# GpSimd issues the gathers of three chunks ahead before each chunk's scatters

## The chip, the cores and the metric

The kernel runs on one core of one Trainium2 chip. The metric is the device time of one execution in microseconds (us). The core has five engines that run side by side: TensorE (PE, its weight loads PEld), VectorE (DVE), ScalarE (ACT), GpSimd (POOL) and SyncE (SP). Each runs its own instructions in the order in which they are written and waits for the others by semaphores. GpSimd also issues the indirect DMAs, which gather or scatter rows by a list of indices.

## The reference

Four graph layers follow each other over 100000 nodes of 64 features and 50000 edges. The change lies in the last one, an attention over the edges that enter a node:

```
h_src = feat[src]
h_dst = feat[dst]
hc = jnp.tanh(jnp.concatenate([h_src, h_dst], axis=-1) @ W_attn.T + b_attn)
e = hc @ w_out
m = jax.ops.segment_max(e, dst, num_segments=N)
ex = jnp.exp(e - m[dst])
denom = jax.ops.segment_sum(ex, dst, num_segments=N)
alpha = ex / denom[dst]
z = jax.ops.segment_sum(alpha[:, None] * h_src, dst, num_segments=N)
x = x + z
```

Here `feat` is the layer normalisation of x with negative values set to zero. Edges are sorted by `dst`, so each node's edges stand side by side.

## The kernel before

Each layer is one or more passes over the edges. The last attention is `layer3()`, one pass. The edges lie as 128 partitions by 392 steps, and a chunk is T = 8 of these steps on all partitions, so there are CH = 49 chunks, taken from the last edges to the first. Tiles come in two copies, by even and odd chunks; the profile prints them without the `3`, as `a_g`, `a_y` and so on, and `at(0, i)` is chunk i.

For each chunk c the work is this. SyncE loads five blocks (x0, p0, half of g). GpSimd gathers the other half of `g[c.k]`: eight indirect DMAs of 128 rows from `sum2b` (`get`, line 810 in the helper `gather`). VectorE's `front(c)` waits for all of it, adds it up into `x` (L2633, L2634), spreads the node's row over its edges (L2637, L1556) and centres it (L1561, L1562). `back(c)` makes the normalised rows `h` (L1044, L2663, L2666). TensorE turns them and multiplies them by the weights, ScalarE takes tanh. `grade(c)` makes scores and the arguments of the exponentials (L2646 to L2656). `total(c)` runs the weighted sums backwards over the eight steps (L2679) and makes the chunk's result `y[c.k]` (L2683 to L2686). GpSimd's `put(c)` then scatters `y[c.k]` into `out`: eight indirect DMAs (L821 in the helper `scatter_valid`).

VectorE's order is `skewed` with lag 0: after a beginning with front and back of chunk 0 it does front(c+1), grade(c), back(c+1), total(c) for c = 0, 1, 2 and so on. The first four of these steps are written out, the next run in a loop of two steps a turn, and grade and total of chunk 48 follow at the end.

GpSimd's order is the loop of 52 turns that the change touches. Its waits are: `get(i)` for `g_used` of chunk i-2 (set behind L2634 of that chunk), and `put(c)` for `y_ready` of chunk c (set behind L2686). VectorE waits for `gathered` ahead of L2633 and for `scattered` of chunk c-2 ahead of L2685. After the pass, `carry_state()` mends the rows of `out` that lie across partitions; all engines meet before it begins.

Of the kernel before, what the change touches and what calls it, by code (L numbers as in the profile page):

```python
# [51 lines left out]
def at(i, k):  # L52
    return Chunk(i + k // 2, k % 2)
# [17 lines left out]
def ready(eng, sems, c, each=1):  # L71

    hold(eng, sems[c.k], (c.half + 1) * each)


def free(eng, sems, c, each=1):

    if not (isinstance(c.half, int) and c.half == 0):
        hold(eng, sems[c.k], c.half * each)
# [145 lines left out]
def build(nc, A, out):  # L225
# [3 lines left out]
    CH = STEPS // T  # L229
# [29 lines left out]
    with top:  # L259
# [549 lines left out]
        def gather(pool, tile, dram_t, idx):  # L809
            return pool.indirect_dma_start(out=tile, out_offset=None, in_=dram_t,  # L810
                                           in_offset=bass.IndirectOffsetOnAxis(ap=idx, axis=0))
# [7 lines left out]
        def scatter_valid(pool, dram_t, idx, tile):  # L819

            return pool.indirect_dma_start(out=dram_t, out_offset=bass.IndirectOffsetOnAxis(ap=idx, axis=0),  # L821
                                           in_=tile, in_offset=None,
                                           bounds_check=dram_t.shape[0] - 1, oob_is_err=False)
# [1644 lines left out]
        def layer3():  # L2468
            ctx = ExitStack()
            W = D + 2  # L2470
            with ctx:
# [39 lines left out]
                @block.sync  # L2511
                def _(sp):
                    def loads(c):
                        free(sp, x_used, c)
                        for to_tile, of in ((x0[c.k][:, 0:T, :], x2s), (x0[c.k][:, T:2 * T, :], x2d),
                                            (p0[c.k][:, 0:T, :], p3s), (p0[c.k][:, T:2 * T, :], p3d),
                                            (g[c.k][:, T:2 * T, :], sum2b)):
                            sp.dma_start(to_tile, behind_cols(rows(of), c)).then_inc(x_in[c.k], 16)

                    def early(c):  # L2520
                        ready(sp, x_ready, c)
                        sp.dma_start(behind_cols(rows(x3d), c), b[c.k][:, :, :]).then_inc(x_out[c.k], 16)

                    def late(c):
                        ready(sp, s_ready, c)
                        sp.dma_start(behind_cols(rows(state3), c), s[c.k][:, :, :]).then_inc(s_out[c.k], 16)

                    streamed(sp, CH, loads, early, late)
                    for k in range(2):
                        n = CH // 2 + (1 - k)  # L2530
                        sp.wait_ge(x_out[k], 16 * n)
                        sp.wait_ge(s_out[k], 16 * n)

                @block.gpsimd
                def _(pool):


                    for to_tile, of in ((seed, x2d), (seed2, p3d), (extra, sum2b)):
                        gather(pool, to_tile[:, :], of, seed_idx[:, :]).then_inc(seeded, 16)

                    def get(c):
                        free(pool, g_used, c)
                        for t in range(T):
                            e = (CH - 1 - c.index) * T + t
                            gather(pool, g[c.k][:, t, :], sum2b, last_i[:, e:e + 1]).then_inc(gathered[c.k], 16)

                    def put(c):
                        ready(pool, y_ready, c)
                        for t in range(T):
                            e = (CH - 1 - c.index) * T + t  # L2550
                            scatter_valid(pool, out, out_i[:, e:e + 1], y[c.k][:, t, :]).then_inc(scattered[c.k], 16)
                    for i in range(CH + 3):
                        if i >= 3:
                            put(at(0, i - 3))
                        if i < CH:
                            get(at(0, i))
                    for k in range(2):
                        pool.wait_ge(scattered[k], 16 * T * (CH // 2 + (1 - k)))

# [270 lines left out]
```

## Time and profile before

| | us |
|---|---|
| median of three runs | 6570.31 |
| lowest and highest of them | 6550.56, 6584.87 |
| the profiled execution | 6593.7 |
| its span | 6591.6 |
| VectorE busy | 4696.4 (71%) |
| GpSimd busy | 3210.1 (49%) |
| TensorE busy | 3790.9 (58%) |

The busy times are over all passes. The pass that is changed begins near 5466 us of the span and ends near 6567 us; outside of it nothing is changed. The profiled execution is 23.4 us above the median, so its rows give lengths and distances, and sums are made against its own 6593.7 us.

### The profile page before, as it was taken

Reading aid. Unit: us, or ns where it says so; the run is one execution under the profiler, and the core shown is the slowest. Engines: PE = TensorE matmul, PEld = TensorE weight load, DVE = VectorE, ACT = ScalarE, POOL = GpSimd, SP = SyncE. Lnnn points to the kernel's source line nnn. Section 1 sums busy time; section 2 is a strip of 40 time slices with the busy share of each in tenths; the row PEclk is TensorE's granted clock in tenths of the full one; section 3 lists DMA queues with packets and bytes.
Section 4 is the critical chain, followed back from the end, with each engine's and each line's share of the span. In section 5 each row is a group of like instructions: output and inputs, shape, how many; then the busy total and the mean of one; then the engine's idle time right before and its main releaser. Section 6 shows DMA issues by size and latency. Waiting matters only on the chain. (4 is left out here: it accounts for less than half of the span.)

```text
span 6591.6 us, 81676 instructions
## 1 busy us (share of the span) xinstructions
PE 3790.9 (58%) x20495; PEld 3049.1 (46%) x20495; DVE 4696.4 (71%) x9739; ACT 1894.0 (29%) x3835; POOL 3210.1 (49%) x3169
## 2 busy tenths in 40 slices
PE   6425532226874997896000788886999992232322
PEld 3212222223333997896000666665899991222221
DVE  9868856655555888886887688885665556777776
ACT  0013321111111333332233233332333332333332
POOL 7424457767774434441000544443444426777776
PEclk8756655555565667766555689887888775555555
DMA  2136643338895444442122777774988863434342
GB/s 54 32 96 190 188 113 77 77 68 126 139 138 109 102 102 102 102 106 52 61 91 83 134 149 155 157 148 102 228 212 203 207 170 101 110 99 110 99 109 61
DMA packets 569127, 784.54 MB, mean 119 GB/s; under 512 B 242049, under 2 KB 260949, under 8 KB 569046
## 3 DMA queue, kind: packets, MB, share of 16 engines
q1 hardware_dynamic: 463390, 682.90, 30.8%
q0 software_dynamic: 100960, 99.77, 20.7%
q10 hardware_dynamic: 4696, 1.07, 0.1%
q14 instruction: 64, 0.52, 0.0%
q8 instruction: 17, 0.28, 0.0%
HBM read 426.48 MB, written 361.09 MB: 119 GB/s over the span
## 5 line engine op out<-in xcount | busy, mean ns | idle before, releaser
L810 POOL DMA_INDIRECT a_g<-sum0b,last_i x392 | 401.6, 1025 | 547.4 <-DVEq L1743 437.9
L810 POOL DMA_INDIRECT rb_g<-sum2a,last_i x392 | 393.1, 1003 | 428.0 <-DVEq L2322 306.7
L810 POOL DMA_INDIRECT ra_g<-act,last_i x392 | 375.2, 957 | 439.8 <-DVEq L2322 329.9
L821 POOL DMA_INDIRECT out<-a_y,out_i x392 | 434.9, 1109 | 165.1 <-issue 136.3
L1794 PE MATMUL a_m_ps<-wrel,a_by_rel 128*128 128x64 f32 x3136 | 510.3, 344 | 0.0
L1794 PEld LDWEIGHTS a_m_ps<-wrel,a_by_rel 128*128 128x128 f32 x3136 | 504.7, 258 | 0.0
L2601 PE MATMUL a_t_ps<-ident,a_h 128*128 128x128 f32 x392 | 96.5, 428 | 691.7 <-DVEq L2669 691.7
L810 POOL DMA_INDIRECT cb_g<-sum0a,last_i x392 | 406.8, 1038 | 155.5 <-issue 136.8
L1794 PE MATMUL rb_m_ps<-wrel,rb_by_rel 128*128 128x64 f32 x3136 | 472.7, 328 | 0.0
L1794 PEld LDWEIGHTS rb_m_ps<-wrel,rb_by_rel 128*128 128x128 f32 x3136 | 471.6, 244 | 0.2
L810 POOL DMA_INDIRECT ca_g<-x_info,src_i x392 | 377.1, 962 | 160.2 <-issue 113.6
L810 POOL DMA_INDIRECT a_g<-sum2b,last_i x392 | 383.0, 977 | 119.4 <-issue 119.4
L2601 PEld LDWEIGHTS a_t_ps<-ident,a_h 128*128 128x128 f32 x392 | 76.9, 224 | 735.5 <-DVEq L2669 735.5
L1794 PE MATMUL ra_m_ps<-wrel,ra_by_rel 128*128 128x64 f32 x3136 | 368.6, 280 | 0.0
L1794 PEld LDWEIGHTS ra_m_ps<-wrel,ra_by_rel 128*128 128x128 f32 x3136 | 367.2, 198 | 0.0
L810 POOL DMA_INDIRECT nf_got<-in_x,idx_j x196 | 221.3, 1129 | 278.1 <-DMA xd<-nf_got 194.5
L1161 PE MATMUL nf_z_ps<-nf_ht,wblock 128*128 128x512 f32 x196 | 182.4, 1086 | 238.1 <-ACT nf_ht L1138 238.1
L1788 DVE SCALAR_TENSOR_TENSOR rb_by_rel<-rb_types,relid,rb_hst 128x1024 f32<-128x1024 bf16 x196 | 241.9, 1296 | 97.1 <-ACT rb_hdt L2205 97.1
L815 POOL DMA_INDIRECT lead<-raw,lead_idx x1 | 1.0, 1012 | 609.1 <-DVE c_extra L1476 609.1
L1040 ACT ACTIVATE a_sq<-a_xc 128x1024 f32<-128x1024 f32 x98 | 103.6, 1057 | 648.0 <-DVE a_xc L1562 648.0
L1320 PE MATMUL ca_t_ps<-ident,ca_h 128*128 128x128 f32 x196 | 54.7, 435 | 380.3 <-DVE ca_h L1385 380.3
L388 PE MATMUL c_t_ps<-ident,turn 128*128 128x128 f32 x2 | 0.9, 475 | 472.4 <-DVEq L378 472.4
(590 smaller groups left out, 10766.4 us busy)
## 6 DMA issues: line engine op xcount, KB each, us to landing
x_info<-nf_x SPq DMA_DIRECT2D x48, 528.0 KB
z_nodes<-nf_z SPq DMA_DIRECT2D x49, 512.0 KB, 3.1
rb_nz<-z_nodes SPq DMA_DIRECT2D x49, 512.0 KB
nf_x<-in_x SPq DMA_DIRECT2D x48, 512.0 KB
cb_nx<-in_x SPq DMA_DIRECT2D x48, 512.0 KB
x_kept<-cb_ny SPq DMA_DIRECT2D x48, 512.0 KB
rb_nx<-x_kept SPq DMA_DIRECT2D x48, 512.0 KB, 5.7
out<-rb_ny SPq DMA_DIRECT2D x48, 512.0 KB, 4.0
```

The source lines that it names most:

```text
L388: nc.tensor.transpose(result[:, 0:P], turn[:, :], ident[:, :]).then_inc(turned, 1)
L810: return pool.indirect_dma_start(out=tile, out_offset=None, in_=dram_t, in_offset=bass.IndirectOffsetOnAxis(ap=idx, axis=0))
L815: return pool.indirect_dma_start(out=tile, out_offset=None, in_=dram_t, in_offset=bass.IndirectOffsetOnAxis(ap=idx, axis=0), bounds_check= ...
L821: return pool.indirect_dma_start(out=dram_t, out_offset=bass.IndirectOffsetOnAxis(ap=idx, axis=0), in_=tile, in_offset=None, bounds_check= ...
L1040: nc.scalar.activation(sq, x, ACT.Square).then_inc(squared[c.k], 1)
L1161: last = nc.tensor.matmul(z_ps[c.k][:, j * 512:(j + 1) * 512], wblock[:, ROOT1, :], ht[c.k][:, j * 512:(j + 1) * 512], start=True, stop=True)
L1320: last = nc.tensor.transpose(t_ps[c.k][:, j * P:(j + 1) * P], h[c.k][:, 2 * j:2 * j + 2, :].rearrange("p t d -> p (t d)"), ident[:, :])
L1788: st.mark(dve.scalar_tensor_tensor(by_rel[:, rr, :], types[:, :], relid[:, rr:rr + 1], turned[:, :], ALU.is_equal, ALU.mult))
L1794: last = nc.tensor.matmul(m_ps[:, t * D:(t + 1) * D], by_rel[:, rr, t * P:(t + 1) * P], wrel[:, which, rr, :], start=(rr == 0), stop=(rr = ...
L2601: last = nc.tensor.transpose(t_ps[:, t * P:(t + 1) * P], h[c.k][:, t, :, :].rearrange("p a d -> p (a d)"), ident[:, :])
```

## The change

In each turn of GpSimd's loop in `layer3()` the two calls change places. In turn i the eight gathers of chunk i are issued first and the eight scatters of chunk i-3 after them. Nothing else in the kernel is changed, and the waits inside `get` and `put` move with them.

```diff
                     for i in range(CH + 3):
+                        if i < CH:
+                            get(at(0, i))
                         if i >= 3:
                             put(at(0, i - 3))
-                        if i < CH:
-                            get(at(0, i))
```

GpSimd's instructions at the beginning of the pass, before (-) and now (+). `a_g<-sum2b` is a gather into g, `out<-a_y` a scatter of y, and the last number counts equal rows in a row:

```order
 L810 DMA seed<-p3d,seed_idx 128x64
 L810 DMA a_extra<-sum2b,seed_idx 128x64
-L810 DMA a_g<-sum2b,last_i 128x64 x24
+L810 DMA a_g<-sum2b,last_i 128x64 x32
 L821 DMA out<-a_y,out_i 100000x64 x8
 L810 DMA a_g<-sum2b,last_i 128x64 x8
```

The gathers of four chunks instead of three now stand ahead of the first scatters, and from there on eights alternate in both kernels: behind the scatters of chunk c came the gathers of chunk c+3, now those of chunk c+4.

GpSimd's instructions at the end of the pass:

```order
 L821 DMA out<-a_y,out_i 100000x64 x8
 L810 DMA a_g<-sum2b,last_i 128x64 x8
-L821 DMA out<-a_y,out_i 100000x64 x8
-L810 DMA a_g<-sum2b,last_i 128x64 x8
-L821 DMA out<-a_y,out_i 100000x64 x24
+L821 DMA out<-a_y,out_i 100000x64 x32
 L2471 UNCONDITIONAL_BRANCH
 L279 ISA
```

The gathers of the last chunk stood ahead of three sets of scatters and now stand ahead of four. The orders of TensorE, VectorE, ScalarE and SyncE are word for word the same.

## Rows read from the trace of the kernel before

**Rows 1.** The page's first line.

```profile
span 6591.6 us, 81676 instructions
```

**Rows 2.** Waits, 5480 to 6560: engine, line, waited for, us in total, times, longest.

```profile
POOL out L821 <- issue: 134.8, 384, 0.7
...
DVE a_x L2633 <- DMA a_g<-sum2b,last_i: 79.3, 47, 4.6
...
POOL out L821 <- DVEq L2687: 28.7, 3, 14.5
```

**Rows 3.** Timeline, pass's start: start, length, engine, line, operation, idle before.

```profile
5489.76 1.23 DVE L2633 TENSOR_TENSOR a_x<-a_x,a_p 128x1024 f32<-128x1024 f32 x1 [0.22 <-DMA a_g<-sum2b,last_i]
...
5509.34 0.20 DVE L2626 COPY a_cur<-slots 128x64 f32<-128x64 f32 x1
5509.57 1.22 DVE L2633 TENSOR_TENSOR a_x<-a_x,a_p 128x1024 f32<-128x1024 f32 x1
5510.09 1.60 POOL L821 DMA_INDIRECT out<-a_y,out_i  x1 [14.49 <-DVEq L2687]
...
5532.10 1.02 POOL L821 DMA_INDIRECT out<-a_y,out_i  x1 [0.30 <-issue]
...
5534.02 1.23 DVE L2633 TENSOR_TENSOR a_x<-a_x,a_p 128x1024 f32<-128x1024 f32 x1 [4.60 <-DMA a_g<-sum2b,last_i]
```

**Rows 4.** Timeline, a middle chunk, VectorE and GpSimd.

```profile
6013.90 0.94 POOL L810 DMA_INDIRECT a_g<-sum2b,last_i  x1 [0.31 <-issue]
...
6015.45 0.20 DVE L2626 COPY a_cur<-slots 128x64 f32 x1 [0.82 <-DVE a_y L2686]
6015.52 1.02 POOL L821 DMA_INDIRECT out<-a_y,out_i  x1 [0.67 <-issue]
...
6017.01 1.23 DVE L2633 TENSOR_TENSOR a_x<-a_x,a_p 128x1024 f32<-128x1024 f32 x1 [1.36 <-DMA a_g<-sum2b,last_i]
...
6024.40 1.22 DVE L1562 SCALAR_TENSOR_TENSOR a_xc<-a_mean,a_x 128x1024 f32<-128x1024 f32 x1
6024.58 1.89 POOL L821 DMA_INDIRECT out<-a_y,out_i  x1 [0.30 <-issue]
...
6035.77 0.94 POOL L810 DMA_INDIRECT a_g<-sum2b,last_i  x1 [0.30 <-issue]
6035.85 0.69 DVE L2686 TENSOR_TENSOR a_y<-a_y,a_x 128x512 f32<-128x512 f32 x1
6036.97 0.20 DVE L2626 COPY a_cur<-slots 128x64 f32 x1 [0.42 <-DVE a_y L2686]
6037.44 1.02 POOL L821 DMA_INDIRECT out<-a_y,out_i  x1 [0.73 <-issue]
...
6038.94 1.23 DVE L2633 TENSOR_TENSOR a_x<-a_x,a_p 128x1024 f32<-128x1024 f32 x1 [1.77 <-DMA a_g<-sum2b,last_i]
```

**Rows 5.** Timeline, two places where GpSimd starts inside a VectorE instruction.

```profile
5483.63 1.27 DVE L1562 SCALAR_TENSOR_TENSOR a_xc<-a_mean,a_x 128x1024 f32<-128x1024 f32 x1
5483.64 0.94 POOL L810 DMA_INDIRECT a_g<-sum2b,last_i  x1 [0.30 <-issue]
...
5578.44 1.22 DVE L2633 TENSOR_TENSOR a_x<-a_x,a_p 128x1024 f32<-128x1024 f32 x1 [2.13 <-DMA a_g<-sum2b,last_i]
5579.12 1.41 POOL L821 DMA_INDIRECT out<-a_y,out_i  x1 [0.30 <-issue]
...
5585.98 1.93 POOL L821 DMA_INDIRECT out<-a_y,out_i  x1 [0.30 <-issue]
```

**Rows 6.** Timeline, the pass's end.

```profile
6522.82 1.23 DVE L2633 TENSOR_TENSOR a_x<-a_x,a_p 128x1024 f32<-128x1024 f32 x1 [1.75 <-DMA a_g<-sum2b,last_i]
...
6543.11 0.98 POOL L821 DMA_INDIRECT out<-a_y,out_i  x1 [10.82 <-DVEq L2687]
...
6554.98 0.69 DVE L2686 TENSOR_TENSOR a_y<-a_y,a_x 128x512 f32<-128x512 f32 x1
6556.53 0.98 POOL L821 DMA_INDIRECT out<-a_y,out_i  x1 [3.41 <-DVEq L2687]
```

## The prediction

> **What bounds the kernel now.** I read the page first [rows 1]: the span is 6591.6 us and the execution took 6593.7 us by the result, so 2.1 us lie around it. The change touches GpSimd's order in one pass, so I went to the waits of that stretch [rows 2]. VectorE waited 79.3 us there for gathered rows, 47 times. GpSimd's waits for VectorE show as only three, 28.7 us in all; everything else stands under "issue". That label misleads, and the timeline of one middle chunk tells why [rows 4].
>
> I call "step c" what VectorE does from one L2633 to the next: front(c+1), grade(c), back(c+1), total(c). The middle step runs from 6017.01 to 6038.94, 21.93 us. VectorE's own work ends with y at 6036.54 (L2686, 35.85 + 0.69), that is 19.53 after L2633 began. Then come 0.42 or 0.82 us ahead of L2626 (the two halves of the loop), its 0.20 and, without a wait, 0.03 (5509.34 and 5509.57 are such a pair [rows 3]). So VectorE alone would take 19.53 + 0.62 + 0.23 = 20.38 us a chunk, and 19.8 in the first steps, which are written out (5489.76 to 5509.57). What is above that is the wait for the gathers: they end at 6014.84 and L2633 starts 2.17 later.
>
> GpSimd in the same chunk: the scatters begin at 6015.52 and the next ones at 6037.44, 21.92 us. A free scatter takes 0.98 [rows 6] and a free gather 0.94, each with 0.30 in front, so sixteen need 8 x 1.28 + 8 x 1.24 = 20.2 us. Three things fill the rest. The first scatter has 0.67 in front of it, not 0.30. The last scatter takes 1.89, not 0.98. Small delays make up the other 0.5.
>
> The 0.67 is the wait for y. The y of one chunk ends at 6036.54, the scatter starts at 6037.44: 0.90. At the pass's end, where the wait is plain, the lag is the same: y of the last chunk ends at 6555.67 and its scatter starts at 6556.53, 0.86 [rows 6]. So GpSimd does wait for y once per chunk, and VectorE waits for the gathers behind those scatters. It is a ring over two chunks: scatters and gathers 21.2, landing 2.2, step 19.5, signal 0.9, together 43.8, half of it 21.9.
>
> The 1.89 is a hold-up by VectorE. That scatter starts at 6024.58, 0.18 into L1562 (6024.40 to 6025.62), and ends at 6026.47, 0.85 after L1562 has ended. The same rule shows elsewhere [rows 5]: a scatter at 5579.12, inside L2633 (5578.44 to 5579.66), ends at 5580.53, 0.87 after it. A gather that begins within 0.01 of L1562's start takes its plain 0.94. So a GpSimd DMA that starts well inside a long two-input VectorE instruction ends 0.86 after that instruction. The Trainium skill (GPSIMD Engine Reference, 1. Specifications) says that GpSimd shares its SBUF interfaces with VectorE and contends with instructions that have two SBUF inputs. It gives this change a result that the order alone would not: by the order alone the gain would be some 76 us, with this contention some 20, as worked out below.
>
> **The change, part by part.** No instruction is added or removed. The eight gathers of chunk i stand ahead of the eight scatters of chunk i-3. What the gathers wait for (L2634 of chunk i-2, set free early in step i-3) is long met; what the scatters wait for, y, is now met one set of gathers later. Queued behind a waiting gather are now the scatters; they lose nothing, since that wait is over before y is made. SP, ScalarE and TensorE keep their orders.
>
> 1. *The first idle time.* GpSimd sat idle 14.49 us until 5510.09 [rows 3]. Chunk 3's gathers (10.0 us) now go there. VectorE then finds them landed and starts at 5509.57 + 19.8 = 5529.4 what it started at 5534.02: 4.6 us gained.
>
> 2. *The lead.* Behind chunk 0's scatters, which still start at 5510.09, stand chunk 4's gathers; they take the place of chunk 3's, end at 5531.8 (5532.10 less the 0.30 ahead of it) and land at 5534.0. VectorE wants them at 5509.57 + 2 x 19.8 = 5549.2. So GpSimd is 15.2 us ahead, and VectorE runs without gather waits until that is used up. GpSimd's time per chunk in this stretch: 5510.09 to 5532.10 is one round of eight scatters and eight gathers, next to a VectorE that mostly ran free, and it took 22.0 us, 1.8 of it hold-ups. I take this value, because the same engines slide past each other there. The ends are 21.5 (the middle chunk's 21.92 without its 0.37 of waiting for y) and 22.6, an estimate: nine two-input instructions of 1.22 or 0.69 us in a step, hit at random, hold a start by 0.15, so sixteen by 2.4. The lead shrinks by 22.0 - 20.38 = 1.6 per chunk and lasts 15.2 / 1.6 = 9.5 chunks. Before, each cost (6522.82 - 5534.02) / 45 = 21.97; now 20.38: 1.59 saved. 9.5 x 1.59 = 15 us; with the ends, 11 to 21.
>
> 3. *The steady state.* Then VectorE again waits for each landing, and the wait for y is gone, since y is an earlier chunk's. One would book 0.37 x 36 = 13 us for that. I book nothing. Count from L2633's start, 0. The gathers ended at -2.17 and the scatters now begin at -1.87, 0.37 earlier. The third starts near +0.7, inside L2633 (0 to 1.22), and so ends at 1.22 + 0.86 = 2.08. Five more starts follow: the fourth at 2.38, the eighth at 2.38 + 4 x 1.29 = 7.54 (the seven intervals from 6015.52 to 6024.58 are 9.06, 1.29 each). L1562 runs from 7.39 to 8.62, so the eighth is held and ends at 9.47. In the middle chunk it ended at 6026.47 - 6017.01 = 9.46. From there everything is as before, the next gathers end at 19.70, land at 21.87, and the period stays 21.9. The pair in [rows 5] has done it already: a third scatter held by L2633 (1.41) and, in the same chunk, the eighth at 5585.98, 0.15 into L1562, with 1.93.
>
> 4. *The end.* Gathers end earlier, but the last step, the last y and the scatter 0.86 behind it stay tied to VectorE. After the last gathers GpSimd has three sets of scatters, then a fourth that waits for y: 11.6 + 10.8 + 10.3 = 32.7 us, while y is ready 35.1 after these gathers (6555.67 - 6520.6). It still waits, 3 us before, about 2 to 3 now. The 10.82 of idle time [rows 6] is filled and gives nothing.
>
> Sum: 4.6 + 15 = 20 us, so 6593.7 - 20 = 6573.7 for a profiled execution like this one. That execution lies 23.4 above the median of 6570.3; against the median the forecast is 6550. The ends 16 and 26 give 6544 to 6554.
>
> **The rivals.**
> *A. The eighth scatter slips ahead of L1562.* It starts 0.15 into it by my count; the closest start that was surely free is within 0.01. If it begins some 0.1 earlier it is free and 0.91 a chunk is gone: GpSimd then takes near 21.2, the lead lasts 15.2 / 0.8 = 19 chunks at 1.59, the other 26 gain 0.75: 4.6 + 30 + 20 = 55 us, 6515. If no hold-up came at all, VectorE would bound the pass: 4.6 + 45 x 1.59 = 76, 6494. For it: 0.1 us decides. Against it: both eighth scatters shown were held at 0.15 and 0.18.
> *B. The lead is lost at once.* If the sliding stretch holds GpSimd at most phases, only the first 4.6 us and a few steps remain: 5 to 10 us, 6563. For it: the 1.60 scatter at 5510.09 is such a hold. Against: the whole round took just 22.0.
> *C. Slower.* Scatters now follow the last gather after 0.30, not 0.67, and may delay its landing, on which every step waits. Over 36 steady chunks the gain of 20 is spent when landing takes 0.56 more than 2.2; with 1 us more it is 16 us slower, 6586, with 1.5 us 34, 6604. Against: at 5531.8 scatters did follow at once (5532.10), and L2633 started 2.2 after.
> *D. A new wait for free y buffers.* total(c) needs the scatters of c-2, which now end about 11.6 after the gathers and are wanted at 20: 6 us of room after a landing of 2.2. It stays hidden.
>
> **How the numbers follow.** The forecast has 0.65, A 0.17, B 0.12, C with D 0.06. A measurement of this kernel tells about 0.5%, 33 us, from no change: faster is below 6537.5, slower above 6603. Faster takes all of A and a part of the forecast for its spread and that of the runs (the three shown lie 34 us apart): 0.27. Slower takes part of C: 0.03. The rest is 0.70. The range goes from within A, 6508, to no gain, 6572.
>
> **What would show it.** Right: the idle 14.49 shrinks to about 4; L2633 of chunk 3 starts at 5529 with no wait; some ten steps of 19.8 to 20.6; then steps of 21.9 with the wait for gathers back at 1.3 to 1.8 and eighth scatters of 1.9, while third scatters of 1.3 appear; VectorE's wait for gathers falls from 79 to about 58. Wrong: eighth scatters at 0.98 late in the pass (A), waits back from the fifth chunk (B), landings over 2.7 after the last gather (C), or an idle time ahead of L2685 (D).

## The result

| | us |
|---|---|
| median before, 6 runs | 6574.14 (6547.31 to 6584.87) |
| median with the change, 6 runs | 6506.66 (6495.95 to 6521.61) |
| ratio | 0.9906, 95% interval 0.9879 to 0.9933 |
| forecast | 6550.0, range 6508 to 6572 |
| profiled execution: span before, after | 6591.6, 6511.0 |

The kernel is 0.9% faster, 62 us by the ratio, where 20 us were forecast. The median of 6506.7 lies just below the range; by the ratio, 0.9906 of the 6570.3 that the forecast started from is 6508.6. The sign was right; the size was not, and neither was the rhythm that the pass settles in. The forecast's own sum, with its ends, gave a gain of 16 to 26 us. The range reached down to 6508 only because it took in a part of rival A, so that the measured time comes so near to it is luck as far as the forecast's own mechanism goes.

The pass itself, from its first L2633 to the end of its last scatter, can be read to a tenth of a us. Before (start, length, engine, line, operation, idle before):

```profile
5476.24 1.22 DVE L2633 TENSOR_TENSOR a_x<-a_x,a_p 128x1024 f32<-128x1024 f32 x1 [6.38 <-DMA a_g<-sum2b,last_i]
...
6565.53 0.98 POOL L821 DMA_INDIRECT out<-a_y,out_i  x1 [0.30 <-issue]
```

After:

```profile
5454.28 1.23 DVE L2633 TENSOR_TENSOR a_x<-a_x,a_p 128x1024 f32<-128x1024 f32 x1 [6.84 <-DMA a_g<-sum2b,last_i]
...
6485.01 0.98 POOL L821 DMA_INDIRECT out<-a_y,out_i  x1 [0.30 <-issue]
```

That is 6566.5 - 5476.2 = 1090.3 us before and 6486.0 - 5454.3 = 1031.7 us after, 58.6 us less. This length is the measure of all experiments below. The rest of the span, where all instructions are the same, was 5501.3 us and 5479.3 us in these two executions and lay between 5466 and 5520 us in the eleven others, so single times differ by about as much as the effects do. The pass repeats far better: two profiled executions of the changed kernel gave 1031.7 and 1031.9 (`after_again` below). For each other kernel it is read from one profiled execution.

Waits in the pass after the change (engine, line, waited for, us in total, times, longest):

```profile
POOL out L821 <- issue: 118.5, 389, 0.3
...
DVE a_x L2633 <- DVE a_cur L2626: 16.7, 44, 0.7
POOL out L821 <- DVEq L2687: 16.0, 3, 8.2
...
DVE a_x L2633 <- DMA a_g<-sum2b,last_i: 6.8, 1, 6.8
```

VectorE waited 79.3 us for gathered rows before [rows 2] and now 6.8 us, once, for the first chunk. The 16.7 us ahead of L2633 are no wait for data: they follow L2626 in every step of the loop. GpSimd waits for y three times, 16.0 us.

The pass's start, which answers to [rows 3]:

```profile
5487.53 1.23 DVE L2633 TENSOR_TENSOR a_x<-a_x,a_p 128x1024 f32<-128x1024 f32 x1
5488.05 1.60 POOL L821 DMA_INDIRECT out<-a_y,out_i  x1 [4.40 <-DVEq L2687]
...
5507.41 1.23 DVE L2633 TENSOR_TENSOR a_x<-a_x,a_p 128x1024 f32<-128x1024 f32 x1
...
5511.02 1.03 POOL L821 DMA_INDIRECT out<-a_y,out_i  x1 [0.30 <-issue]
...
5527.26 1.23 DVE L2633 TENSOR_TENSOR a_x<-a_x,a_p 128x1024 f32<-128x1024 f32 x1
...
5652.38 1.23 DVE L2633 TENSOR_TENSOR a_x<-a_x,a_p 128x1024 f32<-128x1024 f32 x1 [0.31 <-DVE a_cur L2626]
...
5663.40 1.02 POOL L821 DMA_INDIRECT out<-a_y,out_i  x1 [0.30 <-issue]
```

The idle time ahead of the first scatters fell from 14.49 to 4.40 us, and the fourth L2633 began 19.88 us after the third, without a wait, where it was 24.45.

A chunk in the middle, which answers to [rows 4]:

```profile
6005.97 1.23 DVE L2633 TENSOR_TENSOR a_x<-a_x,a_p 128x1024 f32<-128x1024 f32 x1 [0.44 <-DVE a_cur L2626]
6006.96 1.10 POOL L810 DMA_INDIRECT a_g<-sum2b,last_i  x1 [0.30 <-issue]
...
6013.36 1.27 DVE L1562 SCALAR_TENSOR_TENSOR a_xc<-a_mean,a_x 128x1024 f32<-128x1024 f32 x1
6013.38 0.94 POOL L810 DMA_INDIRECT a_g<-sum2b,last_i  x1 [0.30 <-issue]
...
6026.05 0.20 DVE L2626 COPY a_cur<-slots 128x64 f32 x1 [0.42 <-DVE a_y L2686]
6026.19 0.98 POOL L821 DMA_INDIRECT out<-a_y,out_i  x1 [0.30 <-issue]
6026.56 1.23 DVE L2633 TENSOR_TENSOR a_x<-a_x,a_p 128x1024 f32<-128x1024 f32 x1 [0.31 <-DVE a_cur L2626]
6027.48 1.17 POOL L810 DMA_INDIRECT a_g<-sum2b,last_i  x1 [0.30 <-issue]
...
6045.41 0.69 DVE L2686 TENSOR_TENSOR a_y<-a_y,a_x 128x512 f32<-128x512 f32 x1
6045.50 1.45 POOL L821 DMA_INDIRECT out<-a_y,out_i  x1 [0.30 <-issue]
6046.92 0.20 DVE L2626 COPY a_cur<-slots 128x64 f32 x1 [0.82 <-DVE a_y L2686]
6047.55 1.23 DVE L2633 TENSOR_TENSOR a_x<-a_x,a_p 128x1024 f32<-128x1024 f32 x1 [0.43 <-DVE a_cur L2626]
```

The steps are 20.59 (6005.97 to 6026.56) and 20.99 us (to 6047.55) in turn, from chunk 12 to the end. VectorE never waits for a gather. The eighth scatter (6026.19) takes 0.98, not 1.89, and L1562 is met by a gather that begins 0.02 after it and takes its plain 0.94 (6013.38). GpSimd is held for shorter times: the first gathers of both sets (6006.96, 6027.48) start inside L2633 and take 1.10 and 1.17, and, in every other chunk, a scatter that begins 0.09 into L2686 takes 1.45. Added up over a chunk's sixteen DMAs, the hold-ups are 0.56 us here and were 1.34 before.

The pass's end, which answers to [rows 6]:

```profile
6442.32 1.22 DVE L2633 TENSOR_TENSOR a_x<-a_x,a_p 128x1024 f32<-128x1024 f32 x1 [0.31 <-DVE a_cur L2626]
...
6462.59 0.98 POOL L821 DMA_INDIRECT out<-a_y,out_i  x1 [8.23 <-DVEq L2687]
...
6474.46 0.69 DVE L2686 TENSOR_TENSOR a_y<-a_y,a_x 128x512 f32<-128x512 f32 x1
6476.00 0.98 POOL L821 DMA_INDIRECT out<-a_y,out_i  x1 [3.41 <-DVEq L2687]
```

The last scatters start 0.85 after y (6474.46 + 0.69 = 6475.15), as before. From the last L2633 to them it is 33.68 us here and was 33.71: the end gives nothing. The idle time ahead of the scatters of chunk 47 is 8.23 us and was 10.82.

### The profile page after: what moved, and what is told of

Its sections match the earlier page's. It is cut to its first block and busy times, and to the rows that moved or that the text cites. A ratio compares the mean times of both kernels' runs of the same rounds, so it can differ in the third digit from the quotient of the medians.

```text
span 6511.0 us, 81653 instructions
## 1 busy us (share of the span) xinstructions
PE 3753.8 (58%) x20472; PEld 3055.2 (47%) x20495; DVE 4698.8 (72%) x9739; ACT 1892.5 (29%) x3835; POOL 3186.6 (49%) x3169
## 5 line engine op out<-in xcount | busy, mean ns | idle before, releaser
L1794 PEld LDWEIGHTS rb_m_ps<-wrel,rb_by_rel 128*128 128x128 f32 x3136 | 484.8, 249 | 0.0
L821 POOL DMA_INDIRECT out<-a_y,out_i x392 | 403.8, 1030 | 134.5 <-issue 118.5
```

Source lines behind the costliest of these rows:

```text
L1794: last = nc.tensor.matmul(m_ps[:, t * D:(t + 1) * D], by_rel[:, rr, t * P:(t + 1) * P], wrel[:, which, rr, :], start=(rr == 0), stop=(rr = ...
```

## The experiments

"Slow rhythm" means steps of 21.9 with a wait for gathers and eighth scatters of 1.9; "fast rhythm" means steps of 20.6 and 21.0 without that wait. Below, a number behind "pass" is the length defined above, 1090.3 before and 1031.7 with the change. "Lead" is the time from the end of a chunk's last gather to the L2633 that uses it. The edits are shown shortened: declarations of tiles and semaphores are left out.

**lead_lost.** Is the slow rhythm of the prediction's step 3 real, and does GpSimd leave it by itself?

```diff
                     for i in range(CH + 3):
+                        if i == 12:
+                            ready(pool, y_ready, at(0, 10))
                         if i < CH:
                             get(at(0, i))
```

> The changed kernel, but GpSimd waits once, ahead of the gathers of chunk 12, for y of chunk 10, so that it has no lead left there; nothing is left out. The pass is counted from the first L2633 to the end of its last scatter: 1090 us before, 1032 with the change. Theory 1 (two rhythms exist: with a lead GpSimd is held each chunk behind L2633 and keeps VectorE's pace of 20.8; with no lead it is held behind L1562 and both go at 21.9, as the prediction's step 3 has it): the steps behind chunk 12 stay near 21.9 with eighth scatters of 1.9 and waits for gathers of 1.2 to the end; pass 1032 + 13 for the wait + 35 x 1.1 = about 1083. Theory 2 (GpSimd is faster than VectorE at any phase and wins its lead back): steps return to 20.8 after a few chunks; pass about 1032 + 13 = 1045.

Pass 1082.7, theory 1 to within a us. After VectorE had waited once for 11.6 us, all 36 later steps took 21.7 to 22.1 us. The timeline of one (L2635 is the former L2633):

```profile
6014.82 1.04 POOL L821 DMA_INDIRECT out<-a_y,out_i  x1 [0.30 <-issue]
...
6016.79 1.23 DVE L2635 TENSOR_TENSOR a_x<-a_x,a_p 128x1024 f32<-128x1024 f32 x1 [1.82 <-DMA a_g<-sum2b,last_i]
...
6017.47 1.40 POOL L821 DMA_INDIRECT out<-a_y,out_i  x1 [0.30 <-issue]
...
6024.18 1.23 DVE L1562 SCALAR_TENSOR_TENSOR a_xc<-a_mean,a_x 128x1024 f32<-128x1024 f32 x1
6024.32 1.93 POOL L821 DMA_INDIRECT out<-a_y,out_i  x1 [0.30 <-issue]
...
6038.56 1.23 DVE L2635 TENSOR_TENSOR a_x<-a_x,a_p 128x1024 f32<-128x1024 f32 x1 [1.28 <-DMA a_g<-sum2b,last_i]
```

This is step 3 of the prediction as worked out there: scatters follow the gathers at once and have no wait for y; the third starts inside the first addition and takes 1.40; the eighth starts 0.14 into L1562 and takes 1.93; the step is 21.77 us. So the changed kernel has two rhythms, and the instructions alone do not say which one it falls into.

**lead_lost_nudge.** Is it the eighth scatter's hold-up that makes the slow rhythm? The kernel is that of lead_lost, with this edit on top:

```diff
+                        st.link(dve.reduce_sum(mean[c.k][:, :], v, AX.X))
+                        st.link(dve.tensor_copy(nudge[:, :], mean[c.k][:, 0:1]))
+                        dve.scalar_tensor_tensor(xc[c.k][:, :, :], bc(mean[c.k][:, :], 2 * T), -1.0 / D, v,
+                                                 ALU.mult, ALU.add).then_inc(centred[c.k], 1)
-                        centre_apart(dve, st, v, xc[c.k][:, :, :], mean[c.k][:, :], 2 * T, centred, c)
```

> The kernel of the run lead_lost (pass 1082.7, steps of 21.9 behind the lost lead, every eighth scatter 1.9), with one tiny VectorE copy, some 0.25 us with its wait, between L1561 and L1562 in each step, so that L1562 starts later than the eighth scatter, which began 0.15 into it. Theory 1 (that hold-up alone pins the slow rhythm): eighth scatters take 0.98, steps fall to VectorE's own 20.8 + 0.25 = 21.05, pass 1032 + 13 for the lost lead + 48 x 0.25 = 1057; more VectorE work makes the pass 26 us shorter. Theory 2 (the slow rhythm is the ring of landings and waits, whatever the phase): steps stay at 21.9 or grow, pass 1083 to 1095.

Pass 1054.2: the same lost lead, 0.2 us more work for VectorE in each step, and 28 us less than lead_lost. Theory 1.

```profile
6012.42 1.23 DVE L2636 TENSOR_TENSOR a_x<-a_x,a_p 128x1024 f32<-128x1024 f32 x1 [0.32 <-DVE a_cur L2629]
...
6017.38 0.98 POOL L821 DMA_INDIRECT out<-a_y,out_i  x1 [0.30 <-issue]
6018.67 0.99 POOL L810 DMA_INDIRECT a_g<-sum2b,last_i  x1 [0.30 <-issue]
6020.00 1.23 DVE L2645 SCALAR_TENSOR_TENSOR a_xc<-a_mean,a_x 128x1024 f32<-128x1024 f32 x1
...
6033.14 1.23 DVE L2636 TENSOR_TENSOR a_x<-a_x,a_p 128x1024 f32<-128x1024 f32 x1 [0.31 <-DVE a_cur L2629]
```

The last scatter (6017.38) and the gather after it (6018.67) are over before L2645, the former L1562, begins; both take their plain time, as all eighth scatters of this run do. Behind the lost lead the first ten steps or so took 20.7 to 21.8 us; after them most are 20.7 and 21.1 again, and GpSimd won 3 us of lead back (from 2.2 to 5).

**dose_after and dose_before.** What bounds each kernel? The same edit to both:

```diff
                         dve.sem_inc(s_ready[c.k], 1)
+                        st.link(dve.reduce_sum(more[:, :], h[c.k][:, :, 0, :], AX.X))
                         st.link(dve.reciprocal(share[:, :, None], s[c.k][:, :, D:D + 1]))
```

> The changed kernel with one more VectorE instruction in each step (a sum over 512 elements with one input, 0.69 us and some 0.14 behind it, its result unused), ahead of L2683. Theory 1 (with the change VectorE bounds the pass): each of 48 steps grows by 0.83, pass 1032 + 40 = 1072, steps of 21.6. Theory 2 (GpSimd's row of scatters and gathers with its hold-ups bounds it at 20.8 and VectorE only fits in): the extra instruction vanishes in VectorE's slack, pass 1032 to 1040.

Pass 1072.9, steps 21.48 and 21.88: each grew by 0.89. VectorE's own time bounds the pass with the change.

> The kernel before with the same extra VectorE instruction in each step. Theory 1 (a ring over two chunks that holds one VectorE step, one set of scatters, one of gathers, a landing and a signal): half of 0.83 shows per chunk, 46 x 0.42 = 19 us, pass 1090 + 19 = 1109, steps of 22.35. Theory 2 (VectorE's time alone bounds it): 46 x 0.83, pass 1128. Theory 3 (GpSimd alone bounds it): no change, pass 1090.

Pass 1117.2, 27 us more, between theory 1 (19) and theory 2 (38). Steps were 21.9 and 23.2 in turn, 22.5 on average. The ring explains half of the 0.89 per chunk that dose_after measured for this instruction, some 20 us. The other 7 go along with longer hold-ups, which also moved: 1.44 us on average in a set of eight scatters, where it was 1.06. That these hold-ups are the whole of the 7 us is not shown.

```profile
6017.23 1.02 POOL L821 DMA_INDIRECT out<-a_y,out_i  x1 [1.45 <-DVEq L2689]
...
6025.30 1.23 DVE L1562 SCALAR_TENSOR_TENSOR a_xc<-a_mean,a_x 128x1024 f32<-128x1024 f32 x1
6025.47 1.90 POOL L821 DMA_INDIRECT out<-a_y,out_i  x1 [0.30 <-issue]
6027.68 0.98 POOL L821 DMA_INDIRECT out<-a_y,out_i  x1 [0.30 <-issue]
```

Here the seventh scatter (6025.47) is held by L1562 and the eighth (6027.68) is free; in the chunk before it was the eighth that was held. The wait for y now shows under its own name, 1.45.

**half_scatters.** How long is VectorE's step when GpSimd does not press? (The two waits that count scatters are halved too.)

```diff
                         ready(pool, y_ready, c)
-                        for t in range(T):
+                        for t in range(0, T, 2):
```

> The changed kernel with only four of the eight scatters of each chunk; half of the rows of out are left out. GpSimd then has 15 us of work a chunk and VectorE is not held up by it. Theory 1 (with the change VectorE's own step bounds the pass, and 20.6 and 21.0 in turn is that step): the steps stay 20.6 and 21.0, the pass ends 5 us earlier by the last four scatters, 1027. Theory 2 (part of the 20.8 is GpSimd's, and VectorE alone takes the 20.38 of the prediction): steps of 20.2 and 20.6, pass 1009.

Pass 1023.2. The steps are 20.47 and 20.97, 20.72 on average:

```profile
6004.83 1.22 DVE L2633 TENSOR_TENSOR a_x<-a_x,a_p 128x1024 f32<-128x1024 f32 x1 [0.44 <-DVE a_cur L2626]
...
6025.30 1.22 DVE L2633 TENSOR_TENSOR a_x<-a_x,a_p 128x1024 f32<-128x1024 f32 x1 [0.31 <-DVE a_cur L2626]
```

So of the 20.79 of the changed kernel 0.07 goes away with half of the scatters, and the 20.38 of the prediction was 0.34 too low.

**bump4.** Does the fast rhythm stand a push?

```diff
+                        if i == 20:
+                            for t in range(4):
+                                gather(pool, bump[:, t, :], sum2b, last_i[:, t:t + 1]).then_inc(bumped, 16)
                         if i < CH:
                             get(at(0, i))
```

> The changed kernel with four more gathers on GpSimd, once, ahead of the gathers of chunk 20 (into a tile that nobody reads): its lead of 9.9 us becomes 4.9 there. Theory 1 (GpSimd falls in step with VectorE wherever a hold-up takes its 0.5 us of slack, and any lead above zero is enough): VectorE's steps stay at 20.6 and 21.0, a new steady lead between 3 and 6 us, pass 1032. Theory 2 (the fast rhythm needs just the phase it had): GpSimd slides on, the lead runs out within some ten chunks, steps of 21.9 follow, pass 1050 to 1060.

Pass 1062.4: theory 2, 2 us above its range. Up to chunk 19 the steps are those of the changed kernel to 0.05 us. Then the lead went from 10.1 to 4.6, 3.9, 3.3, 2.6 and 2.1 us, and the slow rhythm stayed to the end:

```profile
5917.52 1.22 DVE L2639 TENSOR_TENSOR a_x<-a_x,a_p 128x1024 f32<-128x1024 f32 x1 [0.58 <-DMA a_g<-sum2b,last_i]
...
5924.91 1.23 DVE L1562 SCALAR_TENSOR_TENSOR a_xc<-a_mean,a_x 128x1024 f32<-128x1024 f32 x1
5925.05 1.94 POOL L810 DMA_INDIRECT a_g<-sum2b,last_i  x1 [0.30 <-issue]
...
5939.30 1.23 DVE L2639 TENSOR_TENSOR a_x<-a_x,a_p 128x1024 f32<-128x1024 f32 x1 [1.61 <-DMA a_g<-sum2b,last_i]
```

With 5.5 us less lead, a gather begins 0.14 into L1562 and takes 1.94; once the lead is gone it is the eighth scatter that does. Such a hold-up of 1.0 us in each chunk is more than the 0.5 that GpSimd has to spare.

**unroll_after and unroll_before.** A faster VectorE: its loop in this pass, and in this pass alone, is written out. In the helper `skewed` that comes to:

```diff
-                with dve.Fori(2, pairs) as i:
-                    st.repeat(i, 2, per)
-                    all_parts(i, 0)
-                    all_parts(i, 1)
-                st.repeated(pairs - 2, per)
+                for i in range(2, pairs):
+                    all_parts(i, 0)
+                    all_parts(i, 1)
```

> The changed kernel with VectorE's loop of the pass written out, so that the 0.42 or 0.82 us ahead of L2626 and the 0.31 or 0.44 behind it go (about 0.9 a step, 45 steps). Theory 1 (VectorE bounds the pass at 20.8 and would take 19.85 written out): GpSimd with 20.2 and its hold-ups bounds it then, at 20.3 to 21.5; pass between 1000 and 1055; it is 1010 if a lead of 15 us lasts. Theory 2 (the two engines keep whatever rhythm holds them now, 20.8): pass stays at 1032.

Pass 1071.4, ratio to the kernel before 0.9967 (0.9947 to 0.9987): neither theory. Behind the first step nine took 19.8 to 20.2 us, then the lead ran out at chunk 11, and from there on it is the slow rhythm, 22.0 a step. With steps of 19.85 VectorE is faster than even a GpSimd without hold-ups (20.2), so no lead can last: it fell from 16.5 us at chunk 4 to 2.3 at chunk 12. A VectorE that saves 0.9 us a step made the pass 40 us longer than the change alone has it.

> The kernel before with VectorE's loop of the pass written out, which takes some 0.9 us a step out of VectorE. Theory 1 (the ring over two chunks, which holds the way from L2633 to y but not from y to the next L2633): nothing changes but the waits, which grow from 1.5 to 2.4; pass 1090, steps of 21.9. Theory 2 (VectorE's own time is part of what bounds a chunk): steps shrink by up to 0.9, pass 1050 to 1090.

Pass 1096.0: theory 1, with 6 us on top. The kernel before did not get faster when VectorE did.

**unroll_after_nudge.** Both edits to the changed kernel.

> The kernel of the run unroll_after (VectorE's loop written out: 19.85 a step until the lead is lost at chunk 11, then 21.9; pass 1071.4) with the same tiny copy ahead of L1562. VectorE alone then takes 20.1. Theory 1 (the hold-up of the eighth scatter pins 21.9): GpSimd takes 20.2 plus its other hold-ups, 0.35 behind L2633 and 0.3 in the gathers: steps of about 20.9 to 21.1 once the lead is gone, pass 1015 to 1035, so as fast as the change or faster. Theory 2 (written out, the pass always ends in steps of 21.9): pass 1071 or more.

Pass 1041.7, ratio 0.9923 (0.9895 to 0.995). The direction is that of theory 1, 30 us less than without the copy, but 7 us more than it allows. GpSimd bounds the pass from chunk 14 on with irregular steps of 20.6 to 22.1, and its hold-ups wander from 0.1 to 1.6 us per set of scatters.

**after_nudge and after_again.** The copy in the changed kernel, and the changed kernel itself on the same other chip.

> The changed kernel with the tiny VectorE copy between L1561 and L1562 in each step (0.2 us) and no lead taken away. Theory 1 (VectorE bounds the pass; GpSimd keeps its lead): steps of 20.7 and 21.1, pass 1037, so 5 us longer than with the change alone; the time is the same as the change's within what can be measured. Theory 2 (the copy shifts the phases and the lead is lost on the way): steps near 21 with a lead of 2 to 5, pass 1037 to 1050.

Pass 1036.8, steps 20.71 and 21.07, ratio 0.9904 (0.987 to 0.9938). Theory 1. The lead stays at 17.4 to 17.8 us, not 9.7 to 10.1.

> The changed kernel once more, on another chip, beside after_nudge. Theory 1 (the fast rhythm is found each time, since the lead of the first chunks brings both engines to it): pass 1032, steps of 20.6 and 21.0 from chunk 12 on, time 0.9% below the kernel before. Theory 2 (which rhythm is found hangs on tenths of a us): pass anywhere from 1032 to 1070, and times that lie further apart than those of the kernel before.

Pass 1031.9, the same steps and the same lead of 9.7 and 10.1, ratio 0.9921 (0.9892 to 0.995). Theory 1: the fast rhythm was found in both profiled executions. These times, 6496 to 6527 us, lie no further apart than those of the kernel before on that chip, 6548 to 6586.

## Why the prediction was right and wrong

**The ring of the kernel before: right.** It said that GpSimd's wait for y hides under "issue" and that a chunk takes half of 43.8 us, with VectorE's step in it once per two chunks. unroll_before bears it out: 0.9 us less between y and the next L2633 brought nothing. dose_before shows that hold-ups come on top.

**Step 1, the first idle time: right.** 4.6 us were forecast; L2633 of chunk 3 came 4.57 us earlier against the one before it.

**Step 2, the lead: this is the step that failed.** It had VectorE at 20.38 us a chunk, GpSimd at 22.0, and the lead of 15.2 us used up in 9.5 chunks. The start of the lead was near: 16.5 us from the end of chunk 4's gathers to L2633, 14.3 over a landing of 2.2. GpSimd's 22.0 held for a while: 5488.05 to 5663.40 is 21.9 for each of eight chunks. VectorE's time was wrong. The 20.38 took 0.03 us between L2626 and L2633 from a written-out step [rows 3]; in the loop it is 0.31 or 0.44 (6026.56, 6005.97), which the kernel before hid in its wait for gathers [rows 4]. So the lead shrank from 16.5 at chunk 4 to 12.2 at chunk 8, by 1.1 a chunk and not by 1.6. What mattered more: it assumed that sliding ends only when the lead does. It ended at chunk 12 with 7.5 us left over the landing. A GpSimd chunk without hold-ups takes 20.2, VectorE's step 20.7, so GpSimd falls behind where its hold-ups come to more than 0.5 a chunk and gains where they come to less. In the first eight chunks they came to 1.7 on average; from chunk 12 on they come to 0.56, and there both stay. A held DMA ends a fixed time behind VectorE's instruction, wherever inside it it began, and this ties GpSimd's phase to VectorE's; that this is what keeps the lead constant is read from the rows and was not tested by itself. With VectorE at 20.38 GpSimd would have had only 0.2 to spare.

The sum with the measured terms: 21.97 - 20.79 = 1.18 us saved in each of 45 steps is 53, and with the first 4.6 it is 58; measured 58.6. The forecast had 9.5 steps at 1.59, 15 us, in place of the 53.

**Step 3, the steady state: the mechanism is real and was not reached.** lead_lost shows it hold for hold, with the forecast 21.9, and lead_lost_nudge shows that L1562 and the eighth scatter make it. The 0.37 us of waiting for y bring next to nothing there: its 36 steps are 21.88 on average, those of the kernel before 21.97. The error was to call it where the pass must end up.

**Step 4, the end: the result was right, one detail was not.** It is 33.7 us from the last L2633 to the last scatters in both. But the 10.82 us of idle time were to be filled, and 8.23 are left, since GpSimd still has its lead. In lead_lost, where it has none, that idle time is 0.30 and the last one 3.04, as step 4 has it.

**The rivals.** A gave 6515 for an eighth scatter that slips ahead of L1562, near the measured time. The eighth scatters are indeed 0.98, but not since that scatter came 0.1 us earlier: the whole of GpSimd's row lies 7.5 us ahead. Its second half, VectorE as the bound, is what happened, with 20.8 in place of the 20.4 that gave 6494. B did not occur: the waits did not come back. Nor did D: nothing waits ahead of L2685. C can be read only where L2633 waits for its gathers: in lead_lost, where scatters followed them at once, it starts 2.0 to 2.4 us behind the last one, no later than before.

## What to carry to other kernels

Where two engines wait for each other in turn, issuing one step further ahead need not just remove a wait. In this kernel it opened a second steady rhythm beside the old one. The changed kernel found the fast one in both profiled executions, but one push of four gathers, 5 us, put it into the slow one to the end of the pass. So look for hold-ups pinned to an instruction (in the slow rhythm nearly always the eighth scatter, 1.9 for 0.98), and ask whether a small shift breaks them before speeding anything up: a copy of 0.2 us took 28 us off a slow pass, while 0.9 us less time per step put 40 us on a fast one. Take an engine's own step from a place where its waits are surely met, loop overhead included. That other kernels behave so is not shown.

## What the runs showed of the hardware

A GpSimd indirect DMA that starts well inside a VectorE instruction with two tensor inputs in SBUF, and would otherwise be over sooner, ends 0.81 to 0.90 us after that instruction. It took 1.45 behind L2686, and 1.40 and 1.94 behind L2633 and L1562. In the thirteen traces each that began 0.05 us or more into one of these three was held so, and none that began up to 0.02 us into it took over 0.05 us more than its plain time. Nor did any behind L1561 and L1044, of the same 1.22 us but with one input. VectorE is not held in return: L1562 met by a gather 0.02 us after its start takes 1.27 for 1.23 (6013.36), and one that starts while a DMA is under way takes its plain time.

The Trainium skill (GPSIMD Engine Reference, 1. Specifications) names this contention of two-input instructions; the trace agrees, and its price is read here. That two engines of unlike speed keep one pace for 37 chunks, to 0.02 us, with no semaphore wait of GpSimd's in them, was not expected. Not settled is how far the fast rhythm can be pushed: 5.5 us less lead lost it, the copy's 7.7 us more lead kept it, and nothing between was tried. Nor was it tried on inputs with other times of VectorE or of landing.
